# Padding rows stored during attention, VectorE work ordered behind scatters, and spare products between two stages

### Which function is being tuned?

```python
x = x + attn(layernorm(x))            # x [16,256,128]; Wq, Wk, Wv, Wo [128,128]
# attn: Q = rope(x@Wq+bq), K = rope(x@Wk+bk), V = x@Wv+bv
#       P = softmax(causal(Q K^T / sqrt(128))), result P V Wo + bo
x = x + ffn(layernorm(x))
# ffn:  logits = x @ Wr  (8 experts); w, ind = top_k(logits, 2); w = softmax(w)
#       sum over the two experts e of  w_e * (gelu(x @ W1[e] + b1[e]) @ W2[e] + b2[e])
#       W1 [8,128,512], W2 [8,512,128]
```

### What does the change do?

- SyncE stores padding rows over the whole of every expert's region, in 17 stores of 256 rows for each of the 8 regions (`store_empty`), paced by the steps of attention; a sequence's scatters wait for the store of the rows that they can reach. The eight stores at the counts (`st_tail`), and their table `tail_i`, are gone. The first store stands ahead of the loads of the expert weights in SyncE's queue.
- VectorE's eight low parts of the second weights (`weights_low`), which stand behind the table, wait until GpSimd has written the last scatter of `slots` (`scat_written`).
- TensorE makes 34 products of 256 columns into a bank that nobody reads, behind the same semaphore and ahead of the second stage.
- VectorE's additions of the low results wait until GpSimd has written the last scatter of `ybuf` (`y_written`).
- The eight stores of the output are issued by ScalarE and SyncE in turn, no more by ScalarE alone.

```diff
@@ SyncE
+            regions = slots[0:E * REGION, :].rearrange("(e r) w -> e r w", e=E)
+            def store_empty(q):
+                sp.dma_start(regions[:, TR * q:TR * (q + 1)].rearrange("e (p a) w -> p e (a w)", a=RA),
+                             padt[:, 0:E].rearrange("p e a w -> p e (a w)")).then_inc(st_empty[q % 2], 16)
+            sp.wait_ge(pad_ok, 4)
+            store_empty(0)
             sp.dma_start(wf[:, 0:E * H].rearrange("p (e h) -> p e h", e=E),
                          w1.rearrange("e c h -> c e h")).then_inc(ld_w1, 16)
...
-            sp.wait_ge(pad_ok, 4)
+            for q in range(1, REGION // TR):
+                sp.wait_ge(xnT_ok, min(q, B))
+                if q >= 2:
+                    sp.wait_ge(st_empty[q % 2], 16 * (q // 2))
+                store_empty(q)
...
-            sp.wait_ge(tab, 1)
-            for e, r in enumerate(load_registers(sp, tail_i[:], (E - 1) * REGION + TOK)):
-                sp.dma_start(slots[bass.ds(r, TR), :].rearrange("(p a) w -> p (a w)", a=RA),
-                             padt[:, e].rearrange("p a w -> p (a w)")).then_inc(st_tail, 16)
             sp.wait_ge(tab, TAB_STEPS)
             first_rows = load_registers(sp, head_rows[:, 0:EU], SLOT_ROWS - TR)
             sp.wait_ge(st_pad, 16)
-            sp.wait_ge(st_tail, 16 * E)
+            for par in range(2):
+                sp.wait_ge(st_empty[par], 16 * len(range(par, REGION // TR, 2)))
...
+            ov = out.rearrange("b (a p) c -> p (b a) c", p=P)
+            for g in range(1, HIGHS, 2):
+                tiles = slice(IN_HIGH * g, IN_HIGH * (g + 1))
+                sp.wait_ge(out_ok, g + 1)
+                sp.dma_start(ov[:, tiles, :], osum[:, tiles]).then_inc(st_out, 16)
@@ TensorE, before the second stage (WARM = 34)
+            pe.wait_ge(scat_written, 1)
+            for _ in range(WARM):
+                mm = nc.tensor.matmul(bank[0][:, 0:TR], whl[:, 0, 0:P], whl[:, 0, 0:TR], start=True, stop=True)
+            mm.then_inc(warm_mm, 1)
@@ VectorE
-            nc.vector.tensor_tensor(tail_i[:], ps_cnt[0:1, :], cf_sb[0:1, CF_BASE:CF_BASE + E], ALU.add).then_inc(tab, 1)
-            nc.vector.tensor_scalar(cnt_i[:], ps_cnt, float(TR - 1), None, ALU.add).then_inc(tab, 1)
+            nc.vector.tensor_scalar(cnt_i[:], ps_cnt, float(TR - 1), None, ALU.add).then_inc(tab, 2)
...
-            for n in range(sum(map(len, WEIGHT_STEPS.values())), 2 * E):
+            dve.wait_ge(scat_written, 1)
+            for n in range(E, 2 * E):
                 weights_low(n)
...
+            dve.wait_ge(y_written, 1)
             for g in range(LOWS):
@@ ScalarE, the output
-            for g in range(HIGHS):
+            for g in range(0, HIGHS, 2):
@@ GpSimd, scatter(i, c, a, k) of attention
                 if (a, k) == (0, 0):
                     this = held(pool, q + 1)
+                    chunks = held(pool, 16 * (AU // 2 * i + c // 2 + 1))
                     pool.wait_ge(res0, 2)
+                    pool.wait_ge(st_empty[par], chunks)
...
+                last = isinstance(i, int) and (c, a, k) == (B - 1, NT - 1, TOPK - 1)
                 nc.gpsimd.indirect_dma_start(
                     slots, bass.IndirectOffsetOnAxis(slot[:, par, a, k:k + 1], 0),
-                    rows[:, par, a, :], None).then_inc(scat[par], 16)
+                    rows[:, par, a, :], None, **({"engine_sem": scat_written} if last else {})).then_inc(scat[par], 16)
@@ GpSimd, scatter_y: the same with y_written for the last tile's last half
```

More of the change, by code:

```diff
@@ L147, in block_kernel @@
         nt_i = sb("nt_i", [P, E], I32)
-        tail_i = sb("tail_i", [1, E], I32)
         upto = sb("upto", [P, E, E], F32)
@@ L224, in block_kernel @@
         st_pad = sem("st_pad")
-        st_tail = sem("st_tail")
+        st_empty = [sem("st_empty0"), sem("st_empty1")]
         bvb_ok = sem("bvb_ok")
@@ L282, in block_kernel @@
         res0 = sem("res0")
+        scat_written = sem("scat_written")
+        warm_mm = sem("warm_mm")
         cnt_mm = sem("cnt_mm")
@@ L302, in block_kernel @@
         low_ok = sem("low_ok")
+        y_written = sem("y_written")
         out_ok = sem("out_ok")
@@ L365, in block_kernel @@
         TAB_STEPS = 23
+        WARM = 34
         block = ctx.enter_context(nc.Block())
@@ L1291, in scatter_y @@
                     pool.wait_ge(ys_ok, this)
+                    last = isinstance(i, int) and (c, a) == (TILES - 1, RA - 1)
                     nc.gpsimd.indirect_dma_start(ybuf, bass.IndirectOffsetOnAxis(dest[:, c % EU, a:a + 1], 0),
-                                                 ys[:, c % 3, a, :], None).then_inc(st_y[c % EU], 16)
+                                                 ys[:, c % 3, a, :], None, **({"engine_sem": y_written} if last else {})
+                                                 ).then_inc(st_y[c % EU], 16)
             def estep(i, c, _):
```

### What does the profiler show before the change?

The page is one execution under the profiler, slowest core; times in us unless marked ns, Lnnn a source line. Parts: engine busy times, 40 slices in busy tenths (PEclk is TensorE's granted clock), DMA queues, the critical chain, the costliest instruction groups (busy, mean ns, idle before and its releaser), DMA issues.

```text
span 292.0 us, 8265 instructions
## 1 busy us (share of the span) xinstructions
PE 213.9 (73%) x2113; PEld 187.5 (64%) x2114; DVE 229.2 (78%) x983; ACT 165.7 (57%) x481; POOL 174.8 (60%) x169
## 2 busy tenths in 40 slices
PE   0778875888888888653028999999999999995000
PEld 0557764677777677542026989898998989994000
DVE  4338999999999999977936879788787878889052
ACT  3225764666666666655407777776777777863000
POOL 6001165776776677787500777777777778777500
PEclk9999999999999999955558999999999999999555
DMA  7999001111111111111723564444334343272199
GB/s 219 290 350 294 9 20 39 40 37 37 47 37 37 46 40 43 44 48 47 192 45 57 86 110 102 105 99 109 86 94 97 89 94 86 62 264 108 47 290 282
DMA packets 49829, 30.87 MB, mean 106 GB/s; under 512 B 35369, under 2 KB 42930, under 8 KB 49810
## 3 DMA queue, kind: packets, MB, share of 16 engines
q1 hardware_dynamic: 40608, 18.94, 25.9%
q0 software_dynamic: 4544, 9.48, 10.0%
q10 hardware_dynamic: 4658, 2.23, 2.6%
HBM read 11.90 MB, written 13.61 MB: 87 GB/s over the span
## 4 chain that ended last, share of the span: by engine, by line
issue 29%; DVE 28%; POOL 16%; PE 10%; DMA 10%; ACT 3%; POOLq 1%; SPq 1%; DVEq 1%; ACTq 0%
POOL ybuf L1292 13%; DVE st L650 4%; DVE rope_a L711 4%; DMA ybuf<-ys,dest 3%; DVE rope_b L711 3%; DMA slots<-rows,slot 2%; DVE nmax L726 2%; DMA wf<-ybuf 2%; POOL slots L1261 2%; DVE x_sb L741 2%; DVE rows L751 1%; DVE topi L782 1%; DVE qkT L720 1%; POOL rstd L1248 1%; PE bank L612 1%
## 5 line engine op out<-in xcount | busy, mean ns | idle before, releaser
L1292 POOL DMA_INDIRECT ybuf<-ys,dest x78 | 88.4, 1133 | 42.5 <-issue 23.9
L1204 ACT ACTIVATE hid<-bank,b1c 128x256 f32<-128x256 f32 x156 | 61.2, 475 | 39.9 <-PE bank L614 39.2
L1261 POOL DMA_INDIRECT slots<-rows,slot x64 | 64.3, 1005 | 25.1 <-issue 20.1
L632 PE MATMUL bank<-whl,hhl 128*128 x312 | 57.9, 220 | 0.0
L633 PE MATMUL bank<-whl,hhl 128*128 x312 | 57.6, 219 | 0.0
L631 PE MATMUL bank<-whl,hhl 128*128 x312 | 57.5, 220 | 0.0
L612 PE MATMUL bank<-xtT,whl 128*128 128x256 f16 x156 | 43.3, 278 | 14.5 <-DMA xtT<-slots 13.0
L1038 DVE SCALAR_TENSOR_TENSOR hhl<-hid,hhl 128x1024 f16<-128x1024 f32 x39 | 47.8, 1226 | 1.3
L613 PE MATMUL bank<-xtT,whl 128*128 128x256 f16 x156 | 43.3, 277 | 0.0
L614 PE MATMUL bank<-xtT,whl 128*128 128x256 f16 x156 | 43.3, 277 | 0.0
L1036 DVE TENSOR_SCALAR hhl<-hid 128x1024 f16<-128x1024 f32 x39 | 27.1, 696 | 19.8 <-ACT hid L1204 19.1
(11 more groups left out here) (139 smaller groups left out, 475.3 us busy)
## 6 DMA issues: line engine op xcount, KB each, us to landing
wf<-w SPq DMA_DIRECT2D x1, 2048.0 KB, 9.6
wf<-ybuf SPq DMA_DIRECT2D x4, 512.0 KB, 6.0
wf<-ybuf SPq DMA_DIRECT2D x8, 256.0 KB, 5.4
out<-x_sb ACTq DMA_DIRECT2D x8, 256.0 KB, 4.7
ybuf<-ys,dest POOLq DMA_INDIRECT x78
slots<-padt SPq DMA_DIRECT2D x8, 133.0 KB, 3.7
slots<-rows,slot POOLq DMA_INDIRECT x64
slots<-padt SPq DMA_DIRECT2D x1, 931.0 KB, 6.0
```

The lines of the kernel that those rows point to most:

```text
L632: nc.tensor.matmul(ps, hh, lo, start=False, stop=False)
L1204: op = nc.scalar.activation(hid[:, c % 2, k, :], ps_h[c % 2][k], ACT.Gelu, bias=b1c[:, bass.ds(e, 1), k], scale=1.0 / (XS * WS))
L1261: nc.gpsimd.indirect_dma_start(slots, bass.IndirectOffsetOnAxis(slot[:, par, a, k:k + 1], 0), rows[:, par, a, :], None).then_inc(scat[par] ...
L1292: nc.gpsimd.indirect_dma_start(ybuf, bass.IndirectOffsetOnAxis(dest[:, c % EU, a:a + 1], 0), ys[:, c % 3, a, :], None).then_inc(st_y[c % E ...
```

### How long did it take before?

| | |
|---|---|
| median of 3 runs | 296.17 us (295.01 to 296.75) |
| the profiled execution's own time | 293.97 us |
| its span in the trace | 292.0 us |
| busy: TensorE, VectorE, ScalarE, GpSimd | 213.9, 229.2, 165.7, 174.8 us |
| mean granted TensorE clock | 0.911 of full |
| last product of attention's steps, start of the first expert product | 138.35, 151.26 us |
| last result scatter begins | 273.99 us |

### Faster or slower?

The edit cost 1.3% of the run time.

The changed kernel takes 298.24 us (median of four, 297.87 to 300.2), and the kernel before takes 295.59 us with its fourth execution counted (294.12 to 296.75). The ratio of the two is 1.013, with a 95% interval of 1.009 to 1.018, so the changed kernel is slower, by 1.3%. That is about 3.9 us; the two medians alone are 2.7 us apart. The profiled executions, 293.97 us before and 297.87 us after, differ by 3.9 us, and their spans, 292.0 and 296.0 us, by 4.0.

A forecast was written before the change was run, and what follows sets the result against it. Bounds: TensorE's wait for the last scatter's landing and transposed load between the stages, and GpSimd's last result scatters at the end. 296.17 less 5.5 us of savings plus 1.2 for the attention stores gives 291.9 us, range 288.5 to 297.0.

The forecast's parts named there:

- the term of 1.2 us: Attention: 17 stores of about 1.06 MB, mostly gone by the next landing, cost 1.2 us, including the weights' delay.
- The savings: Last landing 2.4, first tile's products 1.3, GpSimd's finish 1.5, output queues 0.3: 5.5 us in all.
- The way to be slower that I named: Attention: stores lengthen every scatter's landing by 2.5 us and more; some 14 steps lose 0.6 us each; 299.1 us; slower 0.13.
- The slack: Attention: ScalarE waits for a scatter at 96.02, VectorE reads its row at 98.3, so about 1.9 us are free.
- The last scatter's landing: Between the stages: without the tail stores, the last scatter lands in 2.24 instead of 4.71 us; about 2.4 us saved.
- The first tile at the fast clock: Second stage's start: spare products raise the clock, so 12 up products take 0.11 instead of 0.21 us each; 1.3 us saved.
- GpSimd's end: Last result scatters: with VectorE's late additions no longer beside them, GpSimd finishes 1.5 us earlier.
- The two output queues: Output stores at the end: bound by DMA; issuing them from two queues saves perhaps 0.3 us.

### Why was the prediction wrong?

I had forecast 291.9 us, in a range of 288.5 to 297.0, and faster with 0.74; it took 298.24 us, slower by 1.3%.

**The main cause.** The 17 stores of 1064 KB over the experts' regions keep the DMA engines busy without a break where they stand back to back with other large transfers, and there attention's scatters land in about 7 us instead of 2.3. ScalarE may only write the next rows when these have landed, and everything behind it stands still: attention's last scatter begins 7.66 us later. Three runs show it. Without the region stores, with the tail stores in their place and all the rest of the change, the kernel takes 290.72 us (ratio 0.990), and attention is as long as before. With all 17 stores at their places and with all their waits, but of 133 KB each, attention's last scatter begins at 142.78 us, where it began before at 143.12. And with all region stores kept whole, but one 931 KB store moved away from the last of them and the 2 MB load of the second weights spread over eight steps, the ratio is 0.985, and attention's last scatter begins at 143.38 us. Whether the scatters are held in the DMA engines or at the DRAM to which both write, no run separates.

**The step that failed** is the term of 1.2 us that I allowed for the stores in attention; the trace shows 7.7. It was argued from one step in the middle of attention: the store starts after the landing that ScalarE waits for, and is gone before the next. For those steps that was right: from 71.59 to 119.38 us the changed kernel lost 0.3 us in seven steps. But the term was carried over to steps in which that picture did not hold. Before, the weights' loads keep the engines full until 29 us. Of the first stores, which join them, the prediction counted only a small delay of the weights; in truth the engines stayed nearly full until about 60 us, through the scatters of the first sequences (3.7 us lost). And it did not ask what follows the last region store in SyncE's queue: the 931 KB store, which the kernel before issued at 24.61 us and the changed one at 119.06 us (4.4 us lost). Together with 0.3 us between, less the 0.7 us by which the start was early, that is the 7.7 us. The 3.7 us are one execution's: in four traces of kernels with the same program there, the early stretch lost 0.8 to 3.7 us. The savings came to 3.7 us in the traces instead of 5.5, and 7.7 less 3.7 are the 4.0 us by which the span grew.

**The way to be slower that I named**, each of 14 steps losing 0.6 us, gave 299.1 us, close to what was measured, but by another course: two stretches lose almost all. That the 931 KB store, moved alone, gives 3.6 us back at the place that it left speaks against an equal share for each store.

**The slack** of 1.9 us was counted from ScalarE's copy to VectorE's read of the row. In the early stretch about half of the waiting was free: two waits, together 7.5 us longer than before, cost 3.7 us. At the last region store nothing was: ScalarE waited 5.49 us instead of 1.05, and the whole difference of 4.4 us was lost, although VectorE waited only 3.01 us for the copy. TensorE waited 5.15 us there for `prob`, which ScalarE makes behind the copy, and the chain of waits goes that way in both stretches: from the scatter's landing over ScalarE to `prob` and to TensorE's product. So the slack to VectorE's read left out what stands behind the copy in ScalarE's own queue. TensorE's granted clock fell in such a stop too (0.76 from 48 to 54 us, and 1.00 before); what that cost by itself no run here separates.

**The last scatter's landing**, forecast as 2.4 us shorter, was 2.3 shorter (4.88 to 2.57 us until the transposed load is issued).

**The first tile at the fast clock**, forecast as 1.3 us, was mis-sized. The first tile's products themselves do take 0.11 us each, but the spare products need 6.35 us, and start when the last scatter's descriptors are written; with the undisturbed landing the tile is there at about 156.2 us (an estimate: the load's issue at 153.35 plus the 2.87 us of before), and the first up product starts behind them at 157.99. At 0.213 us each at 1.2 GHz and 0.11 at 2.4, 6.35 us mean that about 25 of the 34 ran at 1.2 GHz: the granted clock rose some 5 us after they began, against some 3.7 us after the first product before. The first up product stood 1.38 us later behind the load than before, which takes back the 1.3 us; what is left is the second tile's gain, about 0.5 us (an estimate: the second stage's 3.07 us, less 1.46 at GpSimd's end and 1.12 by which the first tile's own products went faster). With the 931 KB store moved, the ratio was 0.997 without the spare products and 0.994 with them: not told apart, while the traces give them 0.6 us. Two gains of the prediction worked against each other here: the sooner the tile lands, the more the products run past it.

**GpSimd's end**, forecast as 1.5 us, came true: from the start of the sixth scatter from the end to that of the last it is 6.32 us instead of 7.78. The Trainium skill, "GPSIMD Engine Reference", section "1. Specifications", says that GpSimd shares its SBUF interfaces with VectorE and contends with VectorE's instructions that have two SBUF inputs; the additions are of that kind, and the trace agrees: 1.97 us for a scatter beside them, 0.96 without.

**The two output queues**, forecast as 0.3 us, gave nothing that the trace shows: from the last scatter to the end it is 18.35 us instead of 18.01. The additions of the low results end at 283.27 us, 5.62 us after the last scatter began, where the first high addition had started 5.03 us after it. The Trainium skill, "DMA: Bandwidth & Descriptors", section "Issuing engines are not separate DMA queues", says that transfers issued by different engines run on the same 16 DMA engines and interleave. The trace agrees twice: the second queue gained nothing for the output, and GpSimd's scatters, small as they are, landed in 7 us while SyncE's stores filled the engines.

### What carries over to other kernels?

Spare bandwidth is not a mean over a stage: a bulk transfer that fits between two small ones in the steady step does not fit where it meets its neighbours in the queue, so look at what stands ahead of the first and behind the last of a series. A small transfer whose landing frees a buffer is the measure: compare its landing with its slack in every step, above all in the first and the last. Slack to the next reader is not enough either: what stands behind the late instruction in its own engine's queue is late too. And spare products that are sized for one wait must be sized again when the same change shortens that wait.

### What did the runs show of the hardware?

In the two crowded stretches, with the DMA engines at a share of about 0.9 or more, the scatters that the chains show, of 128 rows of 532 bytes each, landed in 5.2 to 8.2 us. Alone one landed in 2.2 to 2.3 us, at the place that the 931 KB store had left in 2.6 to 3.3 us, and beside eight stores of 133 KB in 4.7. With the same stores of padding rows, attention's last scatter began 7.7, 3.0 or 0.3 us later than before, by the places of one 931 KB store and of the 2 MB weight load, in one traced execution each.

TensorE's granted clock averaged 0.50 from 152 to 156 us and 0.89 from 156 to 160 in the changed kernel, so it rose some 5 us after the spare products began at 151.80 us, although they followed each other without a gap; before, it rose some 3.7 us after the first tile's first product. The same 34 products took 5.29 to 6.38 us in five kernels that had them, so by the same working 15 to 26 of them ran at 1.2 GHz: the rise did not come at one fixed time after they began.
